# Newton iterations of a pseudo-inverse on TensorE: four 64x64 tiles in use instead of two, with some factors copied to the other partition half

## What was changed

The 128 matrices are regrouped: the two heads of a slot lie in the two row halves r, and neighbouring slots n go to the two sides, so `side` is the second axis of every buffer (`[P, 2, NQ, LM]`) with NQ = 32 slots of four matrices and four chunks ("quads") of 8 slots. A product of (r, side) reads row half r and writes column half `side`, into a bank of its own for each r: all four 64x64 tiles are used in turn. Its result so changes places (row half and side swap). In the second product the matrices that have changed halves need X·Z in the other half: the sync queue copies those by DMA into `other`. Chunks 0, 1 (EARLY) and 2, 3 (LATE) are worked on in turn, so that TensorE has products of one group while the other group's results are read. GpSimd forms half of the 7 I - X·Z and the first Z; VectorE keeps the rest, ScalarE the copies into `pz`. The loads for the output phase are issued between the copies of iterations 1 to 3. The group norm's semaphores are now cleared and given back, so that the phase has enough of them.

```diff
@@ group_norm_phase: semaphores by nc.alloc_semaphore, returned as `spent`; lstm_phase's GpSimd block: @@
+            for sem in spent:
+                pool.sem_clear(sem)
@@ pinv_phase @@
-        xT = m.sb("i_xT", [P, NP, LM])
-        pz = m.sb("i_pz", [P, NP, 2, LM])
-        tm = m.sb("i_tm", [P, NP, LM])
-        tq = m.sb("i_tq", [P, NP, LM])
+        xT = m.sb("i_xT", [P, 2, NQ, LM])
+        pz = m.sb("i_pz", [P, 2, 2, NQ, LM])
+        other = m.sb("i_other", [P, NQ, LM])
+        tm = m.sb("i_tm", [P, 2, NQ, LM])
+        tq = m.sb("i_tq", [P, 2, NQ, LM])
...
+        def first_product(eng, k, c, side, sem):
+            if k == 0:
+                eng.wait_ge(s_xc, 2 * NQC + 2 * c + side + 1)
+            else:
+                eng.wait_ge(s_new, 2 * NQC * (k - 1) + 2 * c + 2)
+            eng.tensor_tensor(tm[:, side, quads[c], :], both(7.0), pz[:, 0, side, quads[c], :], ALU.subtract).then_inc(sem, 1)
...
+        TILES = [(r, side) for side in range(2) for r in range(2)]
+        EARLY, LATE = (0, 1), (2, 3)
...
+            def move(k, c):                                   # sync queue
+                if k == 0:
+                    sp.wait_ge(s_xc, 2 * NQC + 2 * c + 2)
+                else:
+                    sp.wait_ge(s_new, 2 * NQC * (k - 1) + 2 * c + 2)
+                for side in range(2):
+                    sp.dma_start(other[HEAD[side], quads[c], :], pz[HEAD[1 - side], 0, side, quads[c], :]).then_inc(s_moved[c], 16)
+            for k in range(PINV_ITERS):
+                for c in range(NQC):
+                    move(k, c)
+                    if k in (1, 2):
+                        E.load_v(sp, vals, 0, k - 1, c)
+                    elif k == 3:
+                        E.load_base(sp, tokens, 0, c)
...
+            pool.wait_ge(s_norm, 9)                           # GpSimd
+            for c in range(NQC):
+                for side in range(2):
+                    pool.tensor_tensor(pz[:, 1, side, quads[c], :], natural(c, side),
+                                       inv[:, :].unsqueeze(2).broadcast_to([P, QCH, LM]), ALU.mult).then_inc(s_first, 1)
+                first_product(pool, 0, c, 1, s_tb)
+            for k in range(1, PINV_ITERS):
+                for c in range(NQC):
+                    first_product(pool, k, c, 1, s_tb)
...
+            def product(k, c, left, sem):                     # TensorE
+                for j in range(QCH):
+                    n = QCH * c + j
+                    for r, side in TILES:
+                        mt = nc.tensor.matmul(bank[2 * (c % 2) + r][HEAD[side], j, :], left(r, side, n), tm[HEAD[r], side, n, :],
+                                              start=True, stop=True)
+                mt.then_inc(sem, 1)
+            def first(k, c):
+                pe.wait_ge(s_ta, NQC * k + c + 1)
+                pe.wait_ge(s_tb, NQC * k + c + 1)
+                if c in LATE:
+                    pe.wait_ge(s_tq, 2 * NQC * k + 2 * (c - 2) + 2)
+                elif k:
+                    pe.wait_ge(s_tq, 2 * NQC * (k - 1) + 2 * (c + 2) + 2)
+                else:
+                    pe.wait_ge(s_xc, 2 * NQC + 2 * (c + 2) + 2)
+                product(k, c, lambda r, side, n: pz[HEAD[r], 0, side, n, :], s_q)
+            def second(k, c):
+                pe.wait_ge(s_t2, 2 * NQC * k + 2 * c + 2)
+                pe.wait_ge(s_moved[c], 32 * (k + 1))
+                product(k, c, lambda r, side, n: pz[HEAD[r], 0, side, n, :] if r == side else other[HEAD[r], n, :], s_q)
+            def third(k, c):
+                low = 1 if k == PINV_ITERS - 1 else 0
+                pe.wait_ge(s_tq, 2 * NQC * k + 2 * c + 2)
...
+                for part in range(2):
+                    count = 2 * NQC * k + 2 * c + part + 1
+                    if count > 2:
+                        pe.wait_ge(s_new, count - 2)
+                    for j in range(QCH // 2):
+                        n = QCH * c + QCH // 2 * part + j
+                        for r, side in TILES:
+                            mt = nc.tensor.matmul(wide[part][r][HEAD[side], j, low:2, :].rearrange("p a l -> p (a l)"),
+                                                  tq[HEAD[r], side, n, :], pz[HEAD[r], low:2, side, n, :], start=True, stop=True)
+                    mt.then_inc(s_pz, 1)
+            for k in range(PINV_ITERS):
+                for c in EARLY:
+                    first(k, c)
+                if k:
+                    for c in LATE:
+                        third(k - 1, c)
+                for c in EARLY:
+                    second(k, c)
+                for c in LATE:
+                    first(k, c)
+                for c in EARLY:
+                    third(k, c)
+                for c in LATE:
+                    second(k, c)
+            for c in LATE:
+                third(PINV_ITERS - 1, c)
...
+            def second_product(k, c):                         # VectorE
+                dve.wait_ge(s_q, 2 * NQC * k + DONE[0, c])
+                for r in range(2):
+                    nc.vector.tensor_tensor(tm[:, r, quads[c], :], both(15.0), bank[2 * (c % 2) + r][:, :, :], ALU.subtract
+                                            ).then_inc(s_t2, 1)
+            def last_product(k, c):
+                dve.wait_ge(s_q, 2 * NQC * k + DONE[1, c])
+                for r in range(2):
+                    nc.vector.scalar_tensor_tensor(out=tq[:, r, quads[c], :], in0=bank[2 * (c % 2) + r][:, :, :], scalar=-0.25,
+                                                   in1=both(3.25), op0=ALU.mult, op1=ALU.add).then_inc(s_tq, 1)
+            for c in EARLY:
+                first_product(nc.vector, 0, c, 0, s_ta)
             for k in range(PINV_ITERS):
+                for c in EARLY:
+                    second_product(k, c)
+                for c in EARLY:
+                    first_product(nc.vector, k, c + 2, 0, s_ta)
+                    last_product(k, c)
+                for c in LATE:
+                    second_product(k, c)
+                for c in LATE:
+                    if k + 1 < PINV_ITERS:
+                        first_product(nc.vector, k + 1, c - 2, 0, s_ta)
+                    last_product(k, c)
```

More of the change, by code:

```diff
@@ L58, in make_identity, with group_norm_phase @@
                        base=0, pattern=[[-1, P]], channel_multiplier=1).then_inc(sem, 1)
-def group_norm_phase(nc, sems, x, skew):
+def group_norm_phase(nc, x, skew):
     with ExitStack() as ctx:
@@ L82, in group_norm_phase, with taken @@
         group = m.ps("gn_group", [P, 512])
[L84 to L93, removed]
+        mine = []
+        def taken(name):
+            mine.append(nc.alloc_semaphore(name=name))
+            return mine[-1]
+        s_const = taken("gn_const")
+        s_clear = taken("gn_clear")
+        s_load = [taken(f"gn_load{s}") for s in range(SETS)]
+        s_turned = taken("gn_turned")
+        s_copied = taken("gn_copied")
+        s_stats = taken("gn_stats")
+        s_vec = taken("gn_vec")
+        s_group = taken("gn_group")
+        s_pool = taken("gn_pool")
+        s_store = [taken(f"gn_store{q}") for q in range(DB)]
         VS = 7
@@ L235, in _ @@
             normalise(NK - 1)
+    return mine
 PAIRS = STEPS // (2 * WIN)
@@ L362, in joint_rows, with lstm_phase @@
     return (0, t + 1) if t < SPLIT0 else (t - PERIOD * (SETS - 1) - G + 1, G)
-def lstm_phase(nc, sems, R, A, skew, hidden, weights, biases, x, wqkv, gamma, beta):
+def lstm_phase(nc, sems, spent, R, A, skew, hidden, weights, biases, x, wqkv, gamma, beta):
     W = ["wf0", "wf1", "wc", "wi", "wo"]
@@ L1316 @@
 NCH = NP // PCH
+NQ = NP // 2
+QCH = 8
+NQC = NQ // QCH
 TAPS = 33
@@ L1401, in pinv_phase @@
         s_q = sems.sem("i_q")
-        s_t = sems.sem("i_t")
+        s_first = sems.sem("i_first")
+        s_ta = sems.sem("i_ta")
+        s_tb = sems.sem("i_tb")
+        s_t2 = sems.sem("i_t2")
+        s_tq = sems.sem("i_tq")
+        s_moved = [sems.sem(f"i_moved{c}") for c in range(NQC)]
         s_pz = sems.sem("i_pz")
@@ L1410, in flat, with both @@
             return ap.rearrange("p a l -> p (a l)")
+        def both(k):
+            return eye[k][:, :].unsqueeze(1).broadcast_to([P, QCH, LM])
+        def first_product(eng, k, c, side, sem):
[4 more added lines that the diff above has]
+            eng.tensor_tensor(tm[:, side, quads[c], :], both(7.0), pz[:, 0, side, quads[c], :], ALU.subtract).then_inc(sem, 1)
         x = R.attn2[:, :, :, :].rearrange("p b g l -> p (b g) l")
@@ L1414, in pinv_phase, with natural @@
         chunk = [slice(PCH * c, PCH * c + PCH) for c in range(NCH)]
+        quads = [slice(QCH * c, QCH * c + QCH) for c in range(NQC)]
         HEAD = [slice(0, LM), slice(LM, 2 * LM)]
+        TILES = [(r, side) for side in range(2) for r in range(2)]
+        EARLY, LATE = (0, 1), (2, 3)
+        DONE = {(0, 0): 1, (0, 1): 2, (1, 0): 3, (1, 1): 4, (0, 2): 5, (0, 3): 6, (1, 2): 7, (1, 3): 8}
+        def natural(c, side):
```

(84 more changed lines are left out.)

## What the kernel has to compute

```python
def moore_penrose_pinv(x, iters=6):
    abs_x = jnp.abs(x)
    col = abs_x.sum(axis=-1).max()
    row = abs_x.sum(axis=-2).max()
    z = jnp.swapaxes(x, -1, -2) / (col * row)
    I = jnp.eye(x.shape[-1], dtype=x.dtype)
    for _ in range(iters):
        xz = x @ z
        z = 0.25 * z @ (13.0 * I - xz @ (15.0 * I - xz @ (7.0 * I - xz)))
    return z
...
attn2 = jax.nn.softmax(sim2, axis=-1)          # (16, 8, 64, 64)
attn2_inv = moore_penrose_pinv(attn2)
out = attn1 @ attn2_inv @ (attn3 @ v)
```

## Baseline

| | |
|---|---|
| time, median of 3 (lowest to highest) | 6170.18 us (6168.44 to 6174.66) |
| the profiled execution, its span | 6164.3 us |
| TensorE (PE) busy over the span | 5726.0 us, 93% |
| VectorE (DVE), ScalarE (ACT), GpSimd (POOL) busy | 48%, 52%, 29% |
| the six iterations | 2497 to 2668 us of the span |
| the product with `c3` behind them (L1538) | 2668 to 2680 us |
| POOL TENSOR_TENSOR 128x512 f32 from 128x512 f32, mean of one (L1841, output phase) | 1455 ns |

### Profiler output for the unedited kernel

How to read it: one execution, slowest core, us unless ns; L and a number is a source line. 1 busy time by engine, 2 the same in 40 slices (tenths; PEclk the granted TensorE clock), 3 DMA queues, 4 the chain that set the end, 5 groups by cost and what they waited for, 6 DMA issues and landing times. The chain is left out here.

```text
span 6164.3 us, 243586 instructions
## 1 busy us (share of the span) xinstructions
PE 5726.0 (93%) x102096; PEld 3455.4 (56%) x102096; DVE 2970.5 (48%) x7682; ACT 3194.6 (52%) x9230; POOL 1771.3 (29%) x2114
## 2 busy tenths in 40 slices
PE   5599999997899997999999997999999999999999
PEld 4499888995666665965455554333333333333333
DVE  8577667774877775558888887000000000000000
ACT  5455555564666665358888886333333333333333
POOL 2000000003777773038888887000000000000000
PEclk7799999999999999999999998999999999999999
DMA  8631112125777772237777775111111111111111
GB/s 361 271 111 56 56 56 81 57 83 202 236 223 231 230 217 86 59 103 222 220 220 221 219 221 152 31 46 47 45 47 45 54 51 47 45 46 45 47 47 44
DMA packets 853671, 751.72 MB, mean 122 GB/s; under 512 B 70256, under 2 KB 731760, under 8 KB 849520
## 3 DMA queue, kind: packets, MB, share of 16 engines
q1 hardware_dynamic: 836944, 634.49, 34.4%
q0 software_dynamic: 14208, 101.45, 4.1%
q10 hardware_dynamic: 1440, 0.33, 0.0%
HBM read 425.72 MB, written 308.45 MB: 119 GB/s over the span
## 5 line engine op out<-in xcount | busy, mean ns | idle before, releaser
L2407 PE MATMUL f_junk<-f_idle 128*32 128x384 bf16 x24736 | 1567.1, 323 | 2.0 <-issue 1.7
L2450 ACT ACTIVATE f_y<-f_acc 128x16 f32<-128x16 f32 x4096 | 749.6, 183 | 1558.2 <-PE f_acc L2418 1558.2
L2418 PEld LDWEIGHTS f_acc<-f_y,f_vT 128*32 128x32 f32 x32768 | 649.8, 108 | 1412.9 <-ACT f_y L2450 1400.5
L2418 PE MATMUL f_acc<-f_y,f_vT 128*32 128x16 f32 x32768 | 1050.7, 193 | 59.1 <-issue 10.3
L2365 DVE TENSOR_TENSOR f_sum<-f_turned,f_t 128x512 f32<-128x512 f32 x128 | 88.5, 692 | 1768.3 <-PE f_turned L2400 1768.2
L2407 PEld LDWEIGHTS f_junk<-f_idle 128*32 128x32 bf16 x24736 | 447.7, 96 | 3.6 <-issue 3.5
L2125 DVE TENSOR_REDUCE o_m<-o_bank_l 128x8 f32<-128x512 f32 x512 | 329.5, 685 | 185.1 <-PE o_bank_l L1903 183.5
L524 POOL DMA_DIRECT2D hidden<-l_h x48 | 36.1, 754 | 1200.5 <-DVE l_hsum L724 972.8
L1161 ACT ACTIVATE a_p<-a_s 128x512 f32<-128x512 f32 x512 | 264.0, 603 | 147.6 <-PE a_s L1046 147.6
L647 ACT ACTIVATE l_gate<-l_pf,l_bf 128x256 f32<-128x256 f32 (+7 forms) x512 | 201.8, 445 | 239.2 <-PE l_pf L574 214.7
L2083 ACT ACTIVATE o_p<-o_bank_s 128x512 f32<-128x512 f32 x512 | 264.3, 603 | 84.9 <-PE o_bank_s L1924 84.9
(11 more groups left out here) (277 smaller groups left out, 11976.0 us busy)
## 6 DMA issues: line engine op xcount, KB each, us to landing
o_v<-vals SPq DMA_DIRECT2D x256, 272.0 KB, 3.4
a_hid<-hidden SPq DMA_DIRECT2D x112, 520.0 KB, 4.7
hidden<-l_h POOLq DMA_DIRECT2D x48, 1040.0 KB, 6.3
skew<-gn_skew POOLq DMA_DIRECT2D x8, 6144.0 KB, 23.1
l_x<-skew SPq DMA_DIRECT2D x46, 1024.0 KB, 5.2
vals<-a_v SPq DMA_DIRECT2D x128, 272.0 KB, 3.4
gn_x<-in_x SPq DMA_DIRECT2D x16, 2048.0 KB, 15.6
a_xin<-in_x SPq DMA_DIRECT2D x128, 256.0 KB, 4.5
```

What stands on the lines that cost most here:

```text
L2407: nc.tensor.matmul(junk[rows, :], idle[:, 0:QUAD], idle[:, :], start=True, stop=True)
L2418: mm = nc.tensor.matmul(acc[k % 2][rows, t, :], vT[:, rows], before, start=False, stop=True, skip_group_check=True)
L2450: nc.scalar.activation(y[q][:, u, :], acc[u // RC % 2][:, u % RC, :], ACT.Sigmoid).then_inc(s_y, 1)
```

## On the chip

Change in run time: -0.44%.

| | median (lowest to highest) | beside its runs of the kernel before |
|---|---|---|
| before | 6169.31 us (6167.77 to 6174.66) | |
| after | 6144.19 us (6137.41 to 6144.78) | ratio 0.9956, 95% interval 0.9943 to 0.9969 |

The change makes the kernel 25 us faster, clear of the noise (the two ranges are 23 us apart), where 62 were forecast. The time lies above the forecast range.

A forecast was written before the change was run, and what follows sets the result against it. TensorE, busy 169.18 of 171 us, was taken to bound the six iterations. Iterations save 63 us (108 instead of 171), stages ahead about 5, 6 given back for unseen waits: -62 us, 6108 us, range 6088 to 6136.

The forecast's parts named there:

- Four tiles run together: Six iterations: tiles differing in row half and column group run together; 16 records of 512 columns start within 1.03 us.
- TensorE's work at half, 14.6 us: Six iterations: TensorE's 29 us an iteration on two of four tiles falls to 14.6 us on four.
- Hand-offs: Shared banks, each iteration: 0.94 us a product chunk, 1.4 us its two readings, 0.24 us a hand-off; about 18 us.
- VectorE's whole work: Each iteration: 20 VectorE operations of 0.69 us, 13.9 us, nearly even with TensorE.
- six equal iterations: Pseudo-inverse: six iterations of about 18 us take 108 us instead of 171, saving 63.
- Copies hidden: Each iteration: DMA copies have some 7 us before they are wanted and stay hidden.
- GpSimd's four operations: Each iteration: four operations at 1.455 us each take 5.8 us and stay hidden.
- The clock as the way to the other side: Iterations: waiting TensorE drops to half clock, 33 us an iteration, about 6192 us; slower was given 0.05.
- The stages ahead: Transposes and squares ahead of the iterations lose about 5 us, since ScalarE gives eight scalings of Z away.

## Review

### Why the prediction was wrong

**The main cause.** TensorE's instructions are loaded too slowly for four tiles. The change doubles the tiles at work and leaves the number of instructions as it was: 768 matmul records and 768 weight loads in an iteration. They come in blocks of 256 instructions, and in the six iterations of no trace did a block follow the last one in less than 3.3 us (the least of all is 3.26). Four tiles use up a block in 1.9 us and then stop until the next is there: in the changed kernel 24.1 us of stops in the six iterations, at whole multiples of 254 records from each other, each ending 1.2 to 1.6 us after a block landed. Six blocks an iteration took 20.9 and 21.9 us where the clock was full, and the forecast had 18. With half the matmuls in the first and second products, each moving twice the columns, the stops were gone but for one of 0.7 us: an iteration of the changed kernel took 19.5 us, the six iterations 120 us instead of 142, and the kernel 6117.3 us instead of 6144.2. With matmuls of one column added to that until the count was the old one, the stops came back (17.6 us), the six iterations took 147 us and the kernel 6141.7 us; part of that is TensorE's own time for the added matmuls.

**Four tiles run together: right, and taken for more than it was.** The prediction argued from 16 records on eight tiles that started within 1.03 us, and halved TensorE's time. Inside a block that holds: 128 records of 64 columns started 14.7 ns apart on four tiles, where two tiles had taken 29 ns. But 16 records with their weight loads are an eighth of a block, and over an iteration the loading of the blocks counts, which was not priced. The step that failed is "TensorE's work at half, 14.6 us", taken for the time after which TensorE is free again: its columns do take about that (TensorE was busy 16.6 us in iteration 4), its 1536 instructions, in six blocks, take about 22.

**The warning stood in the trace of the kernel before.** Its 64-column sweeps took 29.1 ns for a record and its weight load, 14.5 ns for an instruction. At that pace a block lasts 3.7 us, and in no trace did one follow another in the iterations in less than 3.3. So more tiles could win about a tenth in the short sweeps; only the third sweep, 54.6 ns for a record of 128 columns, had room. Six blocks at 3.3 to 3.7 us make 20 to 22 us of an iteration of 28.9.

A pace near 29 ns doesn't prove this limit by itself. In the product with `c3`, which moves 16 columns instead of 64, it was the same at full clock. Busy time in two windows of that product, before:

```profile
2668.10:2669.90 1.80, 1.80 (x64) 1.80 (x65) 0.00 (x0) 0.00 (x0) 0.00 (x0) 1.00 0.04 9
2672.00:2679.00 7.00, 7.00 (x136) 7.00 (x135) 0.00 (x0) 0.00 (x0) 0.00 (x0) 0.50 0.01 2
```

From start to start that is 29.2 ns for a record at 2.4 GHz and 53.3 ns at 1.2 GHz (the counts of the rows take in records that began before the window). A quarter of the columns in the same time means that the moved columns don't set the time; but a pace that nearly doubles at the lower clock isn't that of the loading either. Something in TensorE that both have, the weight load of 64 columns for one, takes about as long on two tiles. The kernel before, with half the matmuls and the same columns in its two short sweeps, took 27.95 us an iteration instead of 28.90, which fits both.

The Trainium skill, in "TensorE: Matmul & The Clock Gate", section "Wait — 56ns, not 53.3ns?", says that starts of matmuls never come closer than about 25 ns, however few their columns. By that floor, an estimate, the 768 records of an iteration want 19.2 us. The 29 ns on two tiles agree with such a bound; the 128 records at 14.7 ns on four tiles, and 107 at 15.0 ns behind a stop in iteration 4, do not, and there the measurement decides.

**Hand-offs: right in kind, too small by 1.5 us an iteration, and without the filling of the pipe.** The prediction walked one iteration and got 18 us. Freed of the loading limit, with half the matmuls, it took 19.5 us, four times alike, with TensorE waiting for VectorE's last products 16 times in four iterations, 12.8 us in all. One term of it was short: a first product on VectorE was put at 0.69 us and took 0.82 to 0.98 us where GpSimd's was under way. (VectorE's whole work was near: 20 operations of 0.69 us are 13.8 us, and it was busy for 13.0 us of iteration 4.) Six iterations of 19.5 us are 117; the 120 measured have 3 us more for filling and emptying the pipe, where the sum had six equal iterations. So of the 34 us between 108 forecast and 142 measured, 22 are the loading (142 less 120; the stops themselves add up to 24.1) and 12 are these.

**Copies hidden: right.** Without the copies by DMA, and without their wait, the kernel took 6140.3 us and the six iterations 142.2 us, as with them. With no transfer at all in the first five iterations the six still took 144.3 us. GpSimd's four operations took 6.1 us an iteration, 5.8 forecast, and held TensorE up once, for 0.6 us.

**The clock as the way to the other side: not the cause.** The prediction's rival was that TensorE, waiting, drops to half clock and the kernel gets slower. The mean granted clock over the six iterations was 0.95 after and 0.99 before. So a tenth of the 142 us ran at the lower clock, which can have cost half of that at most, 7 us. But iterations at a clock of 1.00 took 21.9 us with transfers and 23.1 us without any, not 18. The product with `c3` took 1.2 us more than before; after, its clock was 0.50 almost throughout.

**The stages ahead: nearly right.** The transposes and squares ahead of the first product became 4.1 us shorter, forecast 5. Another 8 us, that the pseudo-inverse begins later in the profiled execution after, come from run to run: in six other traces it began anywhere from 2466.1 to 2477.8 us, with no regard to which kernel it was. Without them the two traces give 29 us saved, where the medians give 25.

**How a block comes, and what is open.** The Trainium skill, in "Runtime: NRT & Kernel Launch", section "Instruction fetch mechanics", has each engine load its instructions in blocks of 16 KiB, 256 instructions, and holds this to be hidden behind a dispatch of about 20 cycles each. The trace agrees with the block size, by the 16384 bytes of each and the 254 records from stop to stop. It doesn't agree that the loading is hidden: with four tiles it cost 24.1 us in six iterations, and there the measurement decides. In iterations 3 and 4 of the changed kernel the transfer of the next block began 1.1 to 1.6 us after a stop had ended, took 0.9 to 1.4 us, and TensorE went on 1.2 to 1.5 us after it had landed. What fills the first and the last part is open. So is why iterations at full clock vary between 21 and 24 us.

### What to carry to other kernels

Before small matmuls are spread over more tiles, divide the stretch by all its TensorE instructions, weight loads included (a float32 matmul here is two of each): where that is already near 14.5 ns, as in the short sweeps here, more tiles win little, and only fewer and wider instructions help. Here moving 128 columns through one set of weights was worth as much again as four tiles instead of two, 27 us; in a real kernel the products must be arranged so that two matrices share their weights, which these do not. And a rate read from a burst of 16 records is the rate inside a block of instructions: read it over several blocks. When the profile says "issue" in the middle of a chunk, count the records between such stops: an equal count points to the loading.

### What the runs showed of the hardware

- TensorE stops in the middle of a chunk of matmuls that has passed all its waits, for 0.5 us and more; the profile calls it "issue". With four tiles at 64 columns this came to 15.5 us in four iterations, and to none in the same four with two thirds of the instructions. The stops lie 254 matmul records and weight loads apart, or a multiple, and end 1.2 to 1.6 us after a 16 KB block of instructions has landed.
- A matmul of one column with its weights costs about as much as one of 64 on four tiles: 15 ns a record inside a block, beside 14.7. 1536 matmul records of one column, with their weight loads, added 27 us to the six iterations (147.0 less 120.0), 8.8 ns for an instruction; part of it was hidden in waits.
- On two tiles a record of 16 columns with weights of 64 started every 29.2 ns at 2.4 GHz and every 53.3 ns at 1.2 GHz, and one of 64 columns every 29.1 ns at 2.4 GHz.
- VectorE and GpSimd hold each other up when both read two operands from SBUF. Timeline of GpSimd and of VectorE in iteration 4 of the changed kernel:

```profile
2600.82 1.78 POOL L1439 TENSOR_TENSOR i_tm<-i_eye,i_pz 128x512 f32<-128x512 f32 x1 [7.12 <-ACT i_pz L1651]
2603.52 1.28 POOL L1439 TENSOR_TENSOR i_tm<-i_eye,i_pz 128x512 f32<-128x512 f32 x1 [0.92 <-ACT i_pz L1651]
...
2600.78 0.69 DVE L1439 TENSOR_TENSOR i_tm<-i_eye,i_pz 128x512 f32<-128x512 f32 x1 [1.69 <-ACT i_pz L1651]
...
2604.39 0.96 DVE L1439 TENSOR_TENSOR i_tm<-i_eye,i_pz 128x512 f32<-128x512 f32 x1
2605.27 1.27 DVE L1688 SCALAR_TENSOR_TENSOR i_tq<-i_bank,i_eye 128x512 f32<-128x512 f32 x2
```

GpSimd's operation took 1.78 us where VectorE had begun the same kind just ahead of it (2600.78 us, 0.69 us long), and 1.28 us where it came first; then VectorE's took 0.96 us instead of 0.69. The Trainium skill, in "SBUF — State Buffer", section "SBUF: two separate sides", says that the two share a pair of ports which one of them holds for a whole instruction. The trace agrees: the second one gets to its work when the first is about done. GpSimd's ended at 2604.80 us and VectorE's 0.55 us behind that, 0.14 us less than its 0.69; in the run with half the matmuls, too, VectorE's (begun at 2552.83 us, 0.82 us long) ended 0.55 us behind GpSimd's.
